# Five fp32 weight chunks of a two-block Perceiver kernel given to TensorE undivided, the last tile finished in two halves, Gelu's table loaded earlier, new job orders

## The diff under test

- Five chunks of the first cross-attention (all four query chunks and the output chunk of key head 2) are "whole": the fp32 weights go by DMA straight into a ring buffer, no engine splits them, and TensorE multiplies them as fp32, with one fp32 matmul where there were three bf16 ones. The fp32 latents come from one more VectorE copy for each tile at the start. The attention output of key head 2 is written once by ScalarE in fp32, and VectorE's low part of it is left out.
- The last projection, its bias, Gelu, addition and store are done in two halves of 256 columns for tile 1. Gelu's table is loaded by a small activation ahead of tile 0's quantisation.
- The engines that split the other pieces, and the orders of jobs at the start, in the units of the first cross-attention, in the first block's self-attention and ffn, and in the second block, are changed. Some TensorE filler work ("busy") is added in the first self-attention. A softmax variant with a count of groups per unit (SOFT) is added, and its counts are all zero.

```diff
+ASKED0 = "q/1.2 | | q/2.0 | q/2.1"
+ASKED1 = "q/1.0 q/1.1 | q/1.2 q/1.3 | q/1.4 | q/1.5 | q/1.6 | q/1.7 | | "
+GIVEN0 = "| 0 1 | 2 | 3"
+GIVEN1 = "| | 0 | 1 | 2 | 3 | 4 5 | 6 7"
+BESIDE0 = "vc/0 vl/0 | vc/1 kc/1 | vl/1 q/1.0 | q/1.1 | vc/2 vc/3 | kc/2 | kl/1"
+BESIDE1 = "vc/3 | kc/1 | kc/2 | | | vl/1 | | | | kc/3"
+
+STEPS0 = "n+2 o te+1 t+1 s+3 sm+3 ph+2 pl+2 q q ev ev pe+1 p+1 sx+3"
 STEPS1 = "t+1 n+2 s+3 te+1 ev sm+3 pl+2 ph+2 sx+3 o q p+1 q ev pe+1"
 
 
 
+WHOLE = "wq0_0 wo0_2 wq0_3 wq0_1 wq0_2"
+
+SOFT = "0 0 0 0 0 0 0 0 0 0 0 0 0 0 0 0"
+
 SPLITS = """
-wo0_1=dddd wq0_1=aaaa wq0_2=aaaa wo0_0=adad wo0_3=ddda wo0_2=aaad wq0_3=dadA a0_wq=dddd wk1=aadd a0_wk=dddA a0_wv=dAdA wv1=aada a0_wo=addd up0=ddad
-fe=dddd up1=dddd fc2=dddd down0=dddd down1=dddd wq1_00=ddda wq1_10=aada wq1_01=dddD wq1_20=dddd wo1_00=dddd wq1_11=addd wq1_21=dddd wo1_01=dddD
-wq1_30=dddd wo1_10=dddd wq1_31=ddad wo1_11=Aaaa wo1_20=dddd wo1_21=dddd wo1_30=addd wo1_31=dddd a1_wkv=dadd a1_wq=dddd a1_wo=adad
+wo0_1=dddD wq0_1=dadd wq0_2=ddDd wo0_0=aaad wo0_3=adda wo0_2=Daad wq0_3=DDdA a0_wq=dDdd wk1=addd a0_wk=dddD a0_wv=Dddd wv1=aada a0_wo=aadd up0=DdaA
+fe=dddd up1=ddDd fc2=addA down0=adaa down1=dAAa wq1_00=adda wq1_10=aada wq1_01=dddD wq1_20=AAad wo1_00=dddd wq1_11=addd wq1_21=dDDD wo1_01=dddd
+wq1_30=dddd wo1_10=dddd wq1_31=ddad wo1_11=Adaa wo1_20=dadd wo1_21=dadd wo1_30=dddd wo1_31=dddd a1_wkv=dADa a1_wq=ddda a1_wo=adad
 """
 START = """
-wk0/0.act.pool stat/0 warm0/12 stat/1 wk0/2.act.dve xn/0 xn/1 wk0/1.act.pool xt/0 wk0/3.act.pool xt/1 ctx/0.act.dve warm0/2 ev ctx/2.act.dve
-ctx/1.act.dve ctx/3.act.pool wq0_0/0.act.pool ev kc/0 wq0_0/1.act.pool ev kl/0 wq0_0/2.act.dve wq0_0/3.act.pool wv0/1.act.dve ev q/2 wv0/0.act.pool ev
-q/1 wv0/2.act.pool ev q/0 wv0/3.act.dve ev
+wq0_0 wk0/3.act.pool wk0/0.act.pool warm0/12 xt/0 stat/0 xt/1 stat/1 xn/0 xn/1 wk0/1.act.pool wk0/2.act.dve warm0/2 ctx/0.act.dve ev ctx/1.act.dve
+ctx/2.act.dve kc/0 ctx/3.act.pool ev wv0/2.act.pool ev kl/0 ev q/2 wv0/0.act.pool wv0/1.act.dve q/1 ev ev q/0 wv0/3.act.dve ev
 """
...
 FIRST = """
-o/2.0.01 | o/2.1.01 o/2.2.01 | o/3.0.0 o/3.1.0 | o/2.3.01 o/3.2.0 | o/3.3.0 add1/0 stat1/0 o/3.3.1 o/3.0.1 o/3.1.1 add1/1 o/3.2.1 xn1/0 stat1/1 xt1/0
-sq/0 ev xn1/1 sk/0 ev ev xt1/1 as/0 ev sq/1 am/0 as/2 ax/0 ev am/1 ax/1 sk/1 an/0 am/2 am/3 an/1 ev at/0 ax/2 sv/0 ev an/2 as/4 at/1 ax/3 an/3 am/4
-sv/1 at/2 ax/4 am/5 as/6 ev an/4 vc/0 at/3 ev ax/5 ax/6 am/6 an/5 am/7 ap/0 at/4 an/6 ev at/5 ax/7 ap/1 an/7 ev at/6 ao/0 ev at/7 vc/1 stat2/0 xn2/0
-ap/2 ev ev ap/3 ev xt2/0 ev ao/1 ev up0/0 ev f/0 ev up1/0 stat2/1 ev e/0 ev xn2/1 h0/0 h1/0 g/0 ev xt2/1 ev fc2/0 f/1 routed/0 up0/1 ev ev h0/1 up1/1
-ev e/1 down/0 g/1 h1/1 ev y/0 ev routed/1 yx/0 down/1 stat3/0 fc2/1 xn3/0 xt3/0 ev kc/0 vl/0 y/1 yx/1 ev stat3/1 ev vc/2 xn3/1 ev xt3/1 ev kl/0 kl/1
-ev ev
+o/2.0.01 o/2.3.01 o/2.2.01 | o/2.1.01 | o/3.1.0 o/3.0.0 | | o/3.3.0 add1/0 o/3.2.0 o/3.1.1 stat1/0 o/3.0.1 o/3.3.1 add1/1 o/3.2.1 xn1/0 xt1/0 stat1/1
+sq/0 ev xn1/1 sk/0 ev busy/3 ev xt1/1 as/0 ev sq/1 as/2 am/0 ev ax/0 am/1 ax/1 sk/1 busy/3 busy/2 an/0 am/2 am/3 an/1 busy/2 ev at/0 ax/2 busy/1 sv/0
+ev an/2 as/4 at/1 busy/2 ax/3 an/3 am/4 sv/1 at/2 ax/4 am/5 as/6 ev an/4 vc/0 at/3 ev ax/5 ax/6 am/6 an/5 am/7 ap/0 at/4 an/6 at/5 ev ax/7 an/7 ap/1
+ev at/6 ao/0 ev at/7 stat2/0 vc/1 xn2/0 ev ev ap/2 ap/3 xt2/0 ao/1 ev ev up0/0 ev f/0 ev ev up1/0 stat2/1 ev e/0 ev xn2/1 h0/0 h1/0 g/0 ev xt2/1 ev
+routed/0 fc2/0 f/1 ev up0/1 ev h0/1 up1/1 ev e/1 down/0 ev h1/1 g/1 y/0 ev yx/0 down/1 routed/1 stat3/0 fc2/1 xn3/0 xt3/0 ev kc/0 vl/0 y/1 yx/1 ev
+stat3/1 ev vc/2 xn3/1 xt3/1 ev ev kl/0 kl/1 ev ev
 """
...
 SECOND = """
-o/2.0.01 | o/2.1.01 o/2.2.01 | o/2.4.0 o/2.7.0 | o/2.3.0 o/3.0.0 o/2.6.0 o/2.6.1 o/2.5.0 o/3.1.0 o/3.2.0 | o/3.3.0 o/3.5.0 o/3.4.0 o/3.6.0 o/3.7.0
-add4/0 | stat4/0 o/2.3.1 o/2.4.1 | o/2.5.1 o/2.7.1 ev xn4/0 | xt4/0 | o/3.0.1 o/3.1.1 o/3.2.1 o/3.3.1 wmag o/3.5.1 wsum busy/2 o/3.6.1 o/3.4.1 o/3.7.1
-ev ev wscale wclamp add4/1 wtern busy/2 stat4/1 xn4/1 sk/0 ev sq/0 ev busy/1 rk/0 xt4/1 rq/0 ev sq/1 ev sk/1 mk/0 mq/0 as/0 am/0 ev ev ax/0 warm/2
-am/1 rk/1 ax/1 ev an/0 rq/1 ev as/2 mk/1 am/2 mq/1 an/1 busy/3 ax/2 am/3 sv/0 at/0 as/4 am/4 an/2 busy/2 ax/3 an/3 ev at/1 sv/1 ev at/2 ax/4 as/6 am/5
-at/3 ax/5 am/6 an/4 ax/6 ev an/5 am/7 an/6 ap/0 ap/1 at/4 at/5 an/7 ax/7 ev ev at/6 warm/1 at/7 ao/0 busy/2 ev stat5/0 ap/2 ap/3 ev ev ao/1 warm/0 z/0
-zs/0 quant/0 qt/0 ev stat5/1 ev warm/2 y1/0 z/1 busy/1 ev zs/1 gelu/0 warm/1 qt/1 quant/1 ev y1/1 ev gelu/1 warm/0
+o/2.0.01 | o/2.1.01 o/2.2.01 | o/2.4.0 o/2.7.0 | o/2.3.0 o/2.6.1 o/3.1.0 o/3.2.0 o/2.6.0 o/3.0.0 | o/2.5.0 o/3.3.0 o/3.5.0 o/3.7.0 o/3.4.0 o/3.6.0
+add4/0 | stat4/0 o/2.3.1 o/2.4.1 o/2.7.1 | o/2.5.1 ev xn4/0 | xt4/0 | wmag o/3.1.1 o/3.2.1 o/3.0.1 o/3.5.1 o/3.3.1 ev wsum o/3.4.1 wscale ev o/3.7.1
+add4/1 wclamp o/3.6.1 stat4/1 ev xn4/1 sk/0 ev sq/0 rk/0 ev xt4/1 rq/0 wtern sq/1 ev sk/1 mk/0 mq/0 as/0 ev am/0 ev am/1 rk/1 warm/2 ax/0 ax/1 ev an/0
+rq/1 ev as/2 mk/1 am/2 mq/1 busy/2 an/1 am/3 ax/2 sv/0 at/0 as/4 am/4 an/2 an/3 ax/3 ev at/1 sv/1 ev at/2 ax/4 am/5 at/3 busy/1 am/6 an/4 ax/5 ax/6
+as/6 an/5 ev am/7 an/6 ap/0 ap/1 at/4 ev at/5 an/7 ax/7 busy/1 ev at/6 warm/1 at/7 ao/0 ev stat5/0 ap/2 ap/3 ev ev warm/0 ao/1 z/0 zs/0 quant/0 qt/0
+ev busy/1 stat5/1 ev warm/2 y1/0 z/1 ev busy/3 warm/1 zs/1 gelu/0 qt/1 quant/1 ev y1/1 y1b/1 warm/0 ev gelu/1 ev gelub/1
 """
 
 
@@ -329,6 +338,8 @@
...
+    elif name == "wq0_0":
+        p.begin(name)
...
-        need = latest[name] = min(need, clock[uses[name]] - MARGIN) - PIECES * PACE
+        need = latest[name] = min(need, clock[uses[name]] - MARGIN) - (0 if chunks[name].whole else PIECES * PACE)
     at = {}
-    n, then = 0, 0.0
+    n, then, staged = 0, 0.0, 0
     for n_in, name in enumerate(names):
         c = chunks[name]
-        c.n = n_in
+        if c.whole:
+            continue
+        c.n, staged = staged, staged + 1
 
...
+        xT32 = Carve(GB * KV * X0.hd, k1T[:, :].rearrange("p s v b k -> p (s v b k)"))([KC, TOK], F32)
...
+        def whole_buf(c):
+
+            return ring[0:c.rows, c.slot].rearrange("p s k -> p (s k)").bitcast(F32)[:, 0:c.k * c.m]
...
+        def att32(kv):
+
+            return att0[:, kv % 2].rearrange("p s h t -> p (s h t)").bitcast(F32).rearrange("p (h t) -> p h t", h=4)
...
+        def last_cols(j):
+
+            return slice(0, D) if j.t == 0 else slice(j.half * D // 2, (j.half + 1) * D // 2)
...
+                if c.whole:
+                    if c.freed is not None:
+
+                        sp.wait_ge(*pe_done(c.freed))
+                    sp.dma_start(whole_buf(c), a[c.name]).then_inc(whole_in[c.name], 16)
+                    return
...
-                sp.wait_ge(sm["xo_ok"], t + 1)
-                sp.dma_start(out_dram[t], X[:, t, :]).then_inc(sm["x_out"], 16)
-            sp.wait_ge(sm["x_out"], 16 * NT)
+            finals = [j for j in jobs if j.kind == "gelu"]
+            for n, j in enumerate(finals):
+                sp.wait_ge(sm["xo_ok"], n + 1)
+                sp.dma_start(out_dram[j.t][:, last_cols(j)], X[:, j.t, last_cols(j)]).then_inc(sm["x_out"], 16)
+            sp.wait_ge(sm["x_out"], 16 * len(finals))
 
...
+                    if whole_out(j):
+                        act.activation(att32(j.kv)[0:hd, 4 * j.half:4 * j.half + 4, j.b * L:(j.b + 1) * L],
+                                       pv[0:hd, at:at + 4 * L].rearrange("p (h t) -> p h t", h=4), ACT.Copy).then_inc(sm["pv_free"], 1)
+                        continue
...
+                elif k == "z" and j.t == 0:
+                    act.activation(unused, ones, ACT.Gelu)
                 elif k == "quant":
                     act.wait_ge(sm["qs_ok"], j.t + 1)
                     act.activation(zq[:, j.t, :], zn[:, j.t, :], ACT.Identity, bias=rnd, scale=qscale[:, j.t:j.t + 1]).then_inc(sm["q_ok"], 1)
                 elif k == "gelu":
-                    act.wait_ge(sm["proj_free"], y1_of[j.t])
-                    act.activation(gl[:, j.t, :], yb[:, j.t, :], ACT.Gelu).then_inc(sm["gelu_ok"], 1)
+                    act.wait_ge(sm["proj_free"], y1_of[j.t, j.half])
+                    act.activation(gl[:, j.t, last_cols(j)], yb[:, j.t, last_cols(j)], ACT.Gelu).then_inc(sm["gelu_ok"], 1)
 
...
+                    if k == "xt" and j.s == 0:
+                        dve.tensor_copy(xT32[:, :, j.t * P:(j.t + 1) * P], bank(j).rearrange("p (k t) -> p k t", k=KC)).then_inc(sm["x32_ok"], 1)
...
                 elif k == "y1":
                     dve.wait_ge(sm["proj_full"], j.F + 1)
-                    dve.scalar_tensor_tensor(out=yb[:, j.t, :], in0=proj[j.F % 2], scalar=nfac[:, j.t:j.t + 1], in1=b1_row,
+                    cols = last_cols(j)
+                    dve.scalar_tensor_tensor(out=yb[:, j.t, cols], in0=proj[j.F % 2][:, cols], scalar=nfac[:, j.t:j.t + 1], in1=b1_row[:, cols],
                                              op0=ALU.mult, op1=ALU.add).then_inc(sm["proj_free"], 1)
                 elif k == "gelu":
```

(110 more changed lines are left out.)

29 lines of the change are left out of this document (13 added, 16 removed).

## What the kernel has to compute

```python
# x (32, 64, 512), context (32, 128, 512)
def cross(latents, context, Wq, Wk, Wv, Wo, HD, H, KV=4):   # block 0: HD 96, H 16; block 1: HD 128, H 32
    hidden = concat([context, latents], axis=1)             # 192 keys
    q, k, v = latents @ Wq, hidden @ Wk, hidden @ Wv        # H heads of q share KV heads of k and v
    return softmax(q @ k.T / sqrt(HD)) @ v @ Wo
# block 0: cross attention, causal self-attention (32 heads of 16),
#   ffn: layernorm(relu(x @ up) ** 2 @ down + ((x @ fc1) @ expert * routing) @ fc2)
# block 1: cross attention, causal self-attention with RoPE (32 heads, 8 of k and v),
#   ffn: gelu(quantized(rms_norm(x)) @ ternary(W) + b)
```

## The kernel as it stood

| | before |
|---|---|
| time, median of 3 runs | 485.4 us (485.16 to 485.72) |
| profiled execution, its own time | 486.12 us |
| span of its slowest core (core 5) | 484.6 us |
| spans of all cores | 482.0 to 484.6 us |
| TensorE busy / weight load | 390.2 us (81%) / 262.9 us (54%) |
| VectorE busy | 313.4 us (65%) |
| ScalarE busy | 296.8 us (61%) |
| GpSimd busy | 191.5 us (40%) |
| chain that ended last, by engine | PE 46%, ACT 20%, DVE 17%, issue 12%, DMA 2% |

### One profiled run, no edit

How to read it: one execution, slowest core, us unless ns; L and a number is a source line. 1 busy time by engine, 2 the same in 40 slices (tenths; PEclk the granted TensorE clock), 3 DMA queues, 4 the chain that set the end, 5 groups by cost and what they waited for, 6 DMA issues and landing times.

```text
span 484.6 us, 11244 instructions; the slowest of 8 cores (482.0 to 484.6 us)
## 1 busy us (share of the span) xinstructions
PE 390.2 (81%) x3665; PEld 262.9 (54%) x3665; DVE 313.4 (65%) x702; ACT 296.8 (61%) x917; POOL 191.5 (40%) x185
## 2 busy tenths in 40 slices
PE   3769598987587837789878897799999998885873
PEld 1445466754375423576357486586776654644431
DVE  4655758776746765486649576688576556668673
ACT  2558978887238792232432688767877754379712
POOL 2551744264942222464535343256365244100020
PEclk8789989999879966899989999999999999887598
DMA  7646442234421022222222232024242310000001
GB/s 185 224 133 173 132 151 89 88 97 165 154 88 45 1 89 88 88 89 88 88 88 88 87 137 93 36 89 176 85 153 94 149 58 31 1 1 3 1 2 45
DMA packets 7994, 44.50 MB, mean 92 GB/s; under 512 B 1024, under 2 KB 1152, under 8 KB 3840
## 3 DMA queue, kind: packets, MB, share of 16 engines
q1 hardware_dynamic: 7936, 43.77, 27.0%
HBM read 43.24 MB, written 0.52 MB: 90 GB/s over the span
## 4 chain that ended last, share of the span: by engine, by line
PE 46%; ACT 20%; DVE 17%; issue 12%; DMA 2%; POOL 1%; DVEq 1%; ACTq 0%; SPq 0%; POOLq 0%
PE banks L1286 36%; ACT area L1017 4%; ACT area L941 3%; PE banks L1394 3%; DVE area L1107 2%; DVE halves L1122 2%; ACT halves L957 2%; DMA stage<-w_wk 2%; PE banks L1406 1%; ACT area L948 1%; DVE ring L1073 1%; ACT area L963 1%; ACT ring L937 1%; PE banks L1481 1%; ACT vx L1009 1%
## 5 line engine op out<-in xcount | busy, mean ns | idle before, releaser
L905 POOL TENSOR_TENSOR ring<-stage,ring 128x512 bf16<-128x512 f32 (+4 forms) x145 | 161.0, 1123 | 210.9 <-DVE ring L1073 160.8
L1286 PE MATMUL banks<-xT,ring 128*128 128x256 bf16 (+1 forms) x1116 | 102.0, 249 | 10.3 <-DVE area L1107 2.7
L1286 PEld LDWEIGHTS banks<-xT,ring 128*128 128x128 bf16 x1116 | 87.1, 100 | 23.8 <-issue 14.9
L1286 PE MATMUL banks<-ring,area 128*128 128x512 bf16 (+1 forms) x348 | 85.1, 392 | 4.2 <-DVE area L1107 3.7
L941 ACT ACTIVATE area<-banks 128x256 bf16<-128x256 f32 (+5 forms) x100 | 42.5, 428 | 31.6 <-PE banks L1286 25.4
L1073 DVE CAST ring<-stage 128x512 bf16<-128x512 f32 (+4 forms) x109 | 59.1, 557 | 0.1
L1122 DVE SCALAR_TENSOR_TENSOR halves<-area,small,halves 128x192 bf16<-128x192 f32 x96 | 43.3, 491 | 22.1 <-ACT halves L957 21.9
L1286 PEld LDWEIGHTS banks<-ring,area 128*128 128x128 bf16 (+1 forms) x348 | 34.4, 101 | 41.0 <-issue 10.6
L1107 DVE TENSOR_TENSOR area<-banks,area 128x256 bf16<-128x256 f32 (+3 forms) x76 | 32.9, 434 | 22.3 <-ACT area L941 11.6
L963 ACT ACTIVATE area<-banks 128x768 bf16<-128x768 bf16 x48 | 38.9, 811 | 13.4 <-PE banks L1394 13.2
L1017 ACT ACTIVATE area<-banks,small 128x64 f32<-128x64 f32 x128 | 38.6, 357 | 9.6 <-DVE small L1192 9.5
(11 more groups left out here) (165 smaller groups left out, 620.1 us busy)
## 6 DMA issues: line engine op xcount, KB each, us to landing
stage<-w_wq SPq DMA_DIRECT2D x8, 1024.0 KB, 5.7
stage<-w_wo SPq DMA_DIRECT2D x8, 1024.0 KB, 6.0
stage<-w_wq SPq DMA_DIRECT2D x4, 768.0 KB, 5.3
stage<-w_wo SPq DMA_DIRECT2D x4, 768.0 KB, 6.1
stage<-w_a_wq SPq DMA_DIRECT2D x2, 1024.0 KB, 6.0
stage<-w_a_wo SPq DMA_DIRECT2D x2, 1024.0 KB, 5.9
stage<-w_up SPq DMA_DIRECT2D x2, 1024.0 KB, 5.9
stage<-w_down SPq DMA_DIRECT2D x2, 1024.0 KB, 5.7
```

Of the source, the lines that this page charges most:

```text
L905: pool.tensor_tensor(split(j.c, LO, j.cols), staged(j.c, j.cols), split(j.c, HI, j.cols), ALU.subtract).then_inc(sm["lo_pool"], 1)
L1286: mm = pe.matmul(ps, stat(s), mov(m), start=first and n == 0, stop=last and n == 2, skip_group_check=True)
```

## Forecast, written ahead of the run

The prediction had ScalarE bounding the first cross-attention from 40 to 60 us and TensorE from 80 to 100. Terms -4.5 - 1 + 4 - 1.9 - 2.5 = -5.9 us gave 479.5 us, between 473.5 and 485.5.

## Measured

New time over old: 0.9966, so close to no change.

| | before | after |
|---|---|---|
| time, median | 485.4 us | 484.24 us |
| ratio to before, 95% interval | | 0.9966 (0.9952 to 0.998) |
| profiled execution, its own time | 486.12 us | 484.24 us |
| span of its slowest core | 484.6 us | 482.4 us |
| median span of the 8 cores | 483.4 us | 479.5 us |

The change is a gain of 1.7 us where 5.9 us was forecast. The ratios and the last two rows leave out executions in which one die ran at a lower clock (four of the changed kernel's seven are left), and where the profile of an experiment caught such an execution only cores 4 to 7, on the other die, are used.

The account below looks back on a forecast made before the run.

Parts of the forecast that it names:

- Start: Start of the kernel: first queries no longer wait for their chunk's splits, against two VectorE copies and a query load; 1 us shorter.
- The load order: Start: a query load ahead of the context's, counted against the saved split wait within the net 1 us gain.
- Splits taken from ScalarE: First cross-attention: 17 of 20 high pieces leave ScalarE, 8.7 us of work; 4.5 us credited on the path before 80 us.
- Late fp32 products: First cross-attention: of 7.7 us more TensorE work, half, 4 us, falls where TensorE bounds and lengthens the time.
- The price of an fp32 product: TensorE, 512 columns: one fp32 matmul taken as 0.92 us against 0.68 for three bf16 passes, 0.24 more each.
- Later orders: First self-attention and second block: filler and new job orders return about 2.5 us.
- End: Last stage: Gelu's table load moved early and tile 1 done in halves; 1.9 us shorter together.
- The table load: End: the 1.28 us load leaves the wait for the second quantisation, worth 1 us.
- The halves: End: the chain of bias, Gelu and addition overlaps when done in halves, worth 0.9 us.

## Review

### Why the prediction was wrong: the direction was right, the size was not

The forecast was 479.5 us, 5.9 us less than before; measured was a ratio of 0.9966, 1.7 us less. The main cause is the start, where the first query chunk was given to TensorE whole, as fp32, behind a new list of loads and splits. With that chunk split into bf16 parts again, and with the start of the kernel before, the kernel with all the rest of the change took 0.9913 of the time before. The whole first chunk and its new start thus cost 0.53%, 2.6 us of the missing 4.2.

- **Start, forecast 1 us shorter.** This step failed. It counted the wait for the chunk's splits that falls away, and put the extra work of the first fp32 products into idle time of TensorE. The wait did fall, from 1.47 to 0.43 us. But all three fp32 query jobs of the first chunk lie on the way to the first score product: they took 5.66 us where bf16 took 4.25, and the wait ahead of the second of them, for VectorE to take earlier results out of PSUM, was 1.34 us instead of 0.68. Jobs and waits together took 7.43 us instead of 6.40. Ahead of them, the first key product started at a median of 17.2 us, before at 16.1 and with the first chunk in bf16 and the old list at 15.6, as in the new list GpSimd does two weight splits before the layer norm's power. So the first score product came at a median of 33.6 us, not 31.4. Fp32 jobs and new list together cost about 0.9 us of time (0.9932 with the load moved, told next, against 0.9913; the two intervals overlap); they were not separated.
- **The load order.** The forecast named the 768 KB of the first query chunk, loaded ahead of the context, and gave it almost no cost. The first context split started at a median of 14.5 us; with that load alone moved behind the context, it started at 12.7 us and the ratio fell from 0.9966 to 0.9932, 1.7 us, from two executions of the moved kernel (the two intervals just touch). It came in another way than was expected: the median of the first score product moved by 0.2 us only, the latest core from 35.4 to 33.6 us. The rest of the difference between the two profiles is in the clock of TensorE. From 20 to 40 us the granted clock was 0.91 or less on five cores of the changed kernel, which took 93.0 us for the units, and 1.00 on three, which took 91.3 to 91.6; with the load moved, six cores had 1.00. Of the two levels, 1.2 and 2.4 GHz, 0.91 over 20 us is 1.8 us lost. Why some cores escape the drop was not tested, and with the load still ahead and only the later orders put back five cores escaped it, so that the load decides it is not shown.
- **Splits taken from ScalarE, forecast 4.5 us shorter.** Right in direction. On cores whose clock fell from 20 to 40 us the first eight of the 16 units became 4.5 us shorter, on the three others about 6 us, and four whole chunks against none, in the same unit order, made them 6.8 us shorter. ScalarE bounds there, with 18.46 of 20 us busy, and the splits of all the whole chunks lie in the start and there, those of the late ones too. A part of it is the clock: where TensorE waits for ScalarE it is granted less, 0.96 from 34 to 122 us with no chunk whole and 1.00 with four, which is up to 3.5 us; the kernel before had 0.95 to 0.98. "TensorE: Matmul & The Clock Gate" of the Trainium skill (Part 1, What's actually happening) says that the gate follows how busy TensorE is. The trace agrees: TensorE did 78.5 us of work in those 88 us with the higher clock and 73.3 with the lower. How much of the 6.8 us is clock and how much is ScalarE's time was not separated. That just 4.5 us came out on five cores is in part luck.
- **Late fp32 products, forecast 4 us longer.** This term was too large: the last eight units became 1.3 us longer with whole chunks, in the same unit order, and three late chunks put back into bf16 made the kernel 3.3 us slower, since their splits fell back into the first eight units. What failed was to put half of the 7.7 us that all the fp32 products were said to cost into the stretch where TensorE bounds. Nine of the twelve fp32 query jobs lie before the ninth unit: three in the start, six in the first eight units. Three jobs and the output chunk are left for the last eight, 3 times 0.46 and 8 times 0.24, so 3.3 us more of TensorE work, of which 1.3 us shows. Another 1.1 us there comes with the new unit order, which the forecast gave no term.
- **The price of an fp32 product** came out right: an fp32 query job took 1.85 us in the steady run of two against 1.39 in bf16, so 0.46 us for each product of 256 columns against 0.35 for its three bf16 passes. "FP8 and Floating Point Precision" of the Trainium skill (TensorE Precision Notes) counts four passes for true fp32; the trace agrees, with four times the 0.116 us of one bf16 pass. But the row that the forecast leaned on, 1.08 us for one fp32 matmul of 512 columns, was misread: it is one of two records of one matmul, in stretches where the granted clock was 0.55. Two records took 2.04 us there. In the changed kernel, at clock 1.00, six such products took 5.32 us, 0.89 us each. That the 0.92 us taken was near this is luck as far as that row goes.
- **Later orders, forecast 2.5 us.** Close to what was measured. By medians of the stages the first self-attention became 1.6 us and the second cross-attention 1.3 us shorter and the second self-attention 0.2 us longer, 2.7 us in all. With the old orders put back the mean core was 1.2 us longer and the slowest 2.5 us, in two executions.
- **The ffn, no term in the forecast.** It became 1.0 us longer, with the old orders put back too. There one VectorE addition of one column took 1.13 us instead of 0.16, and the split of the latents waited behind it.
- **End, forecast 1.9 us.** Right: with the old end put back the ratio was 1.0005, which makes 1.9 us. The table load gave 1.1 us, as forecast. The halves gave 0.5 us up to the last addition and about 0.4 us behind it, in the store. They did it in another way than forecast: bias, Gelu and addition in halves took 3.08 us instead of 2.34, but began 1.26 us earlier, since half of the projection was enough for the first.
- **The time is that of the slowest core.** In the profiled executions the median core fell by 3.9 us and the slowest by 2.2, as the cores lay further apart at the first score product. Over several executions the mean fell by 2.6 us and the slowest by 2.0. Another 0.3 us went outside the spans: the time less the slowest span was 1.55 us before and 1.85 us after, 1.5 us with no chunk whole, 1.6 with two and 1.8 with four. What those 0.3 us are stays open.

So in the first cross-attention the units gained more than the forecast said, as the late products cost less, and the start, booked as a gain, took all of that back: by medians 2.2 us gained in the units and 2.2 us lost in the start.

### What to carry to other kernels

A product that costs TensorE more but spares the engines that split paid where those engines bound, and cost in the start, where its jobs lie on the only path (7.43 us instead of 6.40 for three of them with their waits): price a chunk's products where they lie and its splits where they lie, which are not the same place. A load put ahead of the one that the first products need can leave the median core where it was and still delay the latest one (35.4 us instead of 33.6), and the slowest core is the time; compare all cores at the same event, not the median only. Work given to a waiting TensorE can come with a higher granted clock (0.96 to 1.00 here), so read the clock of the stretch before and after.

### What the runs showed of the hardware that was not expected

A VectorE addition of two one-column operands in SBUF, in the gate of the first ffn, took 0.16 us in the kernel before and 1.13 us in the changed one. Core 0, VectorE and GpSimd, before and then after:

```profile
213.51 0.16 DVE L1214 TENSOR_TENSOR small<-small 128x1 f32<-128x1 f32 x1
```

```profile
213.77 1.15 POOL L905 TENSOR_TENSOR ring<-stage,ring 128x512 bf16<-128x512 f32 x1 [3.48 <-DVE ring L1073]
```

```profile
209.03 1.13 DVE L1301 TENSOR_TENSOR small<-small 128x1 f32<-128x1 f32 x1
210.09 0.68 DVE L1181 TENSOR_TENSOR xT<-banks,xT 128x512 bf16<-128x512 f32 x1
```

```profile
209.00 1.15 POOL L963 TENSOR_TENSOR ring<-stage,ring 128x512 bf16<-128x512 f32 x1 [4.24 <-DVE ring L1145]
```

Before, GpSimd's subtraction (the low part of a weight split) began 0.26 us after the VectorE instruction; after, it began 0.03 us ahead of it, and the VectorE instruction ended with it. The same was seen in every variant of the changed kernel. "GPSIMD Engine Reference" of the Trainium skill (1. Specifications) says that the two share their SBUF interfaces, with contention for VectorE instructions with two SBUF inputs; the trace agrees, and the price here is GpSimd's whole instruction. Why GpSimd started earlier was not tested.

An fp32 matmul shows as two records in every kernel here, so a count of them is twice that of the code, and one record's time is about half of the product's. The two records of 512 columns in the kernel before, on core 5, and twelve, so six products, in the changed one:

```profile
420.18 2.04 PE L1434 MATMUL banks<-area,consts_sb 128*128 128x512 f32 x2
```

```profile
107.17 5.32 PE L1520 MATMUL banks<-ring,area 96*128 96x512 f32 x12
```

The granted clock was 0.55 in the first stretch and 1.00 in the second.
